# A decoder layer on eight cores: router scratch in PSUM, adjoining weight rows per partition, loads and orders rearranged

## The chip, the cores and the metric

The kernel runs on the 8 cores of one Trainium2 chip. Each core works on two sequences of the batch of 16 on its own; no core waits for another. The metric is the device time in microseconds of the slowest core; lower is better.

## The reference, cut to what matters

```python
x = _layernorm(x + _L0_attn_ref(x, ...))                    # linear attention (elu + 1 features), FFN 256 -> 1024 -> 256
x = _layernorm(x + _L0_xattn_ref(x, ctx_1024, ctx_1024, ...))   # differential cross attention, 375 context rows
x = _layernorm(x + _L0_ffn_ref(x, ...))                     # causal attention, then a mixture of 8 experts:
...
        h = _rmsnorm(x, ln2_w).reshape(-1, HID)
        logits = jnp.einsum('th,eh->te', h, gate_w)
        rprobs = jax.nn.softmax(logits.astype(jnp.float32), axis=-1)
        topw, topi = jax.lax.top_k(rprobs, TOPK)            # TOPK = 2 of E = 8
        topw = topw / jnp.sum(topw, axis=-1, keepdims=True)
        wfull = jnp.zeros((T, E), jnp.float32).at[jnp.arange(T)[:, None], topi].set(topw)
        for e in range(E):
            w1 = w13[e, :FFN]
            w3 = w13[e, FFN:]
            g = jax.nn.silu(h @ w1.T) * (h @ w3.T)
            out = out + jnp.einsum('tf,hf->th', g, w2[e]) * wfull[:, e:e + 1]
```

x is (16, 112, 256), the context (16, 375, 256), all float32. Every expert is computed for every token, and the router's weights (wfull) pick two of them per token.

## The kernel before, in words

A core calls its two sequences A and B (u = 0 and 1). Each goes through linear attention and its FFN (`linear`), keys and values of the context (`keys`), row maxima of the scores (`maxima`), scores and values (`softmax`), the end of the cross attention (`tail`), causal attention with the router (`causal`) and the experts (`gates`). Products run on TensorE in float32, or in two float32r parts (high and low) where many columns pass: the scores, and experts 3 to 7.

The order of the work on each engine is written out. `MERGE` has a string per engine whose letters say from which of the ways (k and K keys, l and L linear, m maxima, s softmax, r and R tail and causal, g experts, p splitting of expert weights, t high and low parts of h2) the next step comes. `timetable` turns this into `ORDER`; with times of arrival in `ARRIVES` it also decides how many filler matmuls (`warm`, L1365, product of the identity with itself) go into TensorE's planned gaps. Steps are named as in the text: A.kept is the step "kept" of sequence A. Each engine works its list in order, and semaphores order the engines among themselves.

**Loads.** SyncE's queue issues x[0], the query and key part of w_qkvT (512 KB), half of the proj pieces, x[1], the value part (256 KB), w_outT, the rows of biases spread over 112 partitions (ROW, 805 KB), B1, ROPE, w1T, w2T, five late weights, then experts as their slots come free. ScalarE's queue issues the other proj pieces, the context of A, WkT and WvT, and later the context of B. `chunked` puts row c * 128 + p of a weight into partition p, so a partition gets two separate rows of DRAM. The context's row k * 125 + p goes to partition p. TensorE waits for the loads at L1370 (x), at the first projection (qk0), at the value product, and at A.ctxT0 (L1390, transposes of the context).

**Router.** `causal` on VectorE copies the eight logits of a token from PSUM to SBUF (lg_sb, L1266), takes the negated maximum (lmax, L1269), compares each logit with each (gt L1272, eq L1274, both into CMP, 64 values per token in SBUF), breaks ties by index (tie, L1277, times the constant TRI), adds (ahead, L1280), sums to a place (place, L1283), compares the place with 2 (top, L1286), multiplies the exponentials by that (kept, L1290), sums (total, L1293), inverts (rtotal, L1296) and scales (weights, L1299, into WF). All these read and write SBUF.

**Experts.** 16 units m0 to m15: m0 to m2 are experts 0 to 2 for A, m3 and m4 experts 2 and 1 for B, m5 to m14 the halves of experts 3 to 7 for both sequences jointly (pairs j0 to j4), m15 expert 0 for B. A unit has up matmuls (L1356), tanh on ScalarE (th, L914), HG (hg, L1325) and GU (gu, L1330) on VectorE, down matmuls (L1716, or L1757 for the joint ones) and an accumulation (acc, L1317). For each pair ScalarE rounds the raw weights to a high part in three pieces (hi0 to hi2, L941) and GpSimd subtracts it from the raw weights for the low part (lo0 to lo2, L806, 128x1024 each). h2_hi (L924, ScalarE) and h2_lo (L1305, VectorE) do the same for the activations; m5's up matmuls wait for both sequences' h2_lo.

The down matmuls of even and odd early units go to PSUM banks 0 and 1 of the pair PS, the joint ones to banks 0, 1 or 2, 3. A's logits are in bank 1, B's in bank 3.

## Time and profile before

| | us |
|---|---|
| median of 3 runs (lowest, highest) | 249.42 (249.34, 249.94) |
| the profiled execution | 250.55 |
| span of its slowest core, core 4 | 248.8 |
| span of its fastest core, core 3 | 240.0 |
| TensorE busy on core 4 | 227.3 |
| VectorE busy | 145.2 |
| ScalarE busy | 107.8 |
| GpSimd busy | 79.5 |

The span runs from the first to the last instruction of a core. The page describes the slowest core; cores and stretches can be looked at one by one. Engines in the rows: PE is TensorE's matmul, PEld its weight load, DVE VectorE, ACT ScalarE, POOL GpSimd, and SPq or ACTq a queue that issues DMAs. A group of rows says in brackets how long the engine sat idle before it and what ended that.

### The profile page before, as it was taken

How to read it: one execution, taken by the hardware profiler on the slowest of the kernel's cores; microseconds unless marked ns; L12 is line 12 of the kernel's file. 1: busy time of each engine (PE TensorE's matmuls, PEld its weight loads, DVE VectorE, ACT ScalarE, POOL GpSimd, SP SyncE). 2: the span in 40 equal slices, each digit the busy share in tenths (PEclk: the TensorE clock that was granted, in tenths of full speed). 3: DMA queues.
4: the chain of work that ended last, by engine and by line, in shares of the span. 5: the costliest groups of instructions: out<-in, count | busy, mean ns of one | idle time of the engine just before them, and what ended most of it. 6: DMA issues, size and time to landing. Idle time of an engine off the chain costs nothing.

```text
span 248.8 us, 4401 instructions; the slowest of 8 cores (240.0 to 248.8 us)
## 1 busy us (share of the span) xinstructions
PE 227.3 (91%) x1770; PEld 186.5 (75%) x1770; DVE 145.2 (58%) x311; ACT 107.8 (43%) x197; POOL 79.5 (32%) x107
## 2 busy tenths in 40 slices
PE   7596999998999999999899999999929999999992
PEld 7556879966886666777555676778929999999981
DVE  0001437046797956999537543764999555546544
ACT  0222444634317876536785623462160125657210
POOL 8502003014000120004225635221966003898302
PEclk9866899999999999999999999999986999999999
DMA  6899410000071970250004300000000496300001
GB/s 125 234 205 344 124 59 0 4 0 1 4 211 42 279 229 3 79 176 0 4 0 133 122 3 0 0 3 0 0 0 3 134 293 210 126 3 0 3 0 37
DMA packets 8412, 19.86 MB, mean 80 GB/s; under 512 B 1450, under 2 KB 5720, under 8 KB 7368
## 3 DMA queue, kind: packets, MB, share of 16 engines
q1 hardware_dynamic: 6896, 18.25, 24.9%
q10 hardware_dynamic: 1496, 1.33, 2.1%
q8 instruction: 14, 0.23, 0.4%
q14 instruction: 6, 0.05, 0.1%
HBM read 19.35 MB, written 0.23 MB: 79 GB/s over the span
## 4 chain that ended last, share of the span: by engine, by line
PE 68%; DVE 13%; DMA 7%; POOL 6%; issue 2%; ACT 2%; ACTq 1%; POOLq 0%; DVEq 0%
PE psum L1356 34%; DMA CTX_RAW<-in_ctx 7%; PE psum L1559 5%; PE psum L1757 5%; PE psum L1716 4%; PE psum L1584 4%; PE psum L1597 4%; DVE SM L1290 3%; PE psum L1516 3%; PE psum L1647 2%; POOL SMX L724 2%; PE psum L1370 1%; PE psum L1626 1%; POOL SM L724 1%; POOL big L771 1%
## 5 line engine op out<-in xcount | busy, mean ns | idle before, releaser
L1149 DVE TENSOR_REDUCE MX<-psum 112x1 f32<-112x375 f32 x64 | 31.1, 538 | 1.9 <-PE psum L1559 1.6
L903 ACT ACTIVATE STAGE<-psum 125x448 f32<-125x448 f32 x48 | 23.7, 544 | 11.8 <-PE psum L1584 11.0
L1356 PE MATMUL psum<-QHL,WH 128*128 128x224 f32 x160 | 27.6, 277 | 0.0
L1356 PEld LDWEIGHTS psum<-TT,FF_RAW 128*128 128x128 f32 x192 | 24.3, 201 | 1.7 <-issue 1.0
L1356 PE MATMUL psum<-TT,FF_RAW 128*128 128x112 f32 x192 | 25.2, 285 | 0.0
L1356 PEld LDWEIGHTS psum<-QHL,WH 128*128 128x128 f32 x160 | 24.4, 192 | 0.1
L722 POOL TENSOR_TENSOR SM<-SM,EPSV 112x1 f32<-112x1 f32 x10 | 1.9, 189 | 66.6 <-DVE SM L1033 57.8
L1559 PE MATMUL psum<-KS,QS 128*112 128x376 f32 x64 | 20.5, 377 | 0.1
L914 ACT ACTIVATE TH<-psum 128x448 f32<-128x448 f32 x16 | 8.7, 542 | 27.4 <-PE psum L1356 27.4
L1325 DVE SCALAR_TENSOR_TENSOR HG<-TH,psum 128x448 f32<-128x448 f32 x16 | 9.9, 619 | 17.9 <-ACT TH L914 17.8
L1365 PE MATMUL psum<-ident 128*128 128x128 f32 x112 | 18.0, 308 | 1.6 <-POOL ident L682 1.6
L1584 PE MATMUL psum<-QS,KS 128*125 128x448 f32 x48 | 17.9, 412 | 0.7 <-ACT STAGE L903 0.7
L1365 PEld LDWEIGHTS psum<-ident 128*128 128x128 f32 x112 | 16.3, 219 | 2.8 <-POOL ident L682 1.6
L806 POOL TENSOR_TENSOR KS<-LATE_RAW,WH 128x1024 fp32r<-128x1024 f32 x6 | 14.1, 2365 | 3.1 <-ACT WH L941 3.1
L1559 PEld LDWEIGHTS psum<-KS,QS 128*112 128x112 f32 x64 | 10.6, 175 | 4.8 <-DVE MX L1149 2.4
L1356 PE MATMUL psum<-TT,IN_RAW 128*128 128x112 f32 x96 | 13.9, 301 | 0.0
L1356 PEld LDWEIGHTS psum<-TT,IN_RAW 128*128 128x128 f32 x96 | 13.3, 215 | 0.6 <-issue 0.5
L1356 PE MATMUL psum<-QHL,KS 128*128 128x224 f32 x48 | 13.2, 274 | 0.0
L1597 PE MATMUL psum<-STAGE,XV 125*32 125x112 f32 x384 | 12.5, 263 | 0.0
L1584 PEld LDWEIGHTS psum<-QS,KS 128*125 128x125 f32 x48 | 8.5, 185 | 4.6 <-ACT STAGE L903 3.2
L782 POOL TENSOR_TENSOR big<-big,SM 112x448 f32<-112x448 f32 x8 | 7.6, 953 | 13.2 <-DVE SM L1241 13.2
L1597 PEld LDWEIGHTS psum<-STAGE,XV 125*32 125x32 f32 x384 | 8.7, 109 | 4.0 <-ACT STAGE L903 2.1
(228 smaller groups left out, 508.3 us busy)
## 6 DMA issues: line engine op xcount, KB each, us to landing
FF_RAW<-in_w13P SPq DMA_DIRECT2D x3, 1024.0 KB, 5.9
LATE_RAW<-in_w13P SPq DMA_DIRECT2D x3, 1024.0 KB, 5.8
IN_RAW<-in_w13P SPq DMA_DIRECT2D x2, 1024.0 KB, 8.1
LATE_RAW<-in_e_w2P SPq DMA_DIRECT2D x3, 512.0 KB, 6.9
FF_RAW<-in_w1T SPq DMA_DIRECT2D x1, 1024.0 KB, 15.1
FF_RAW<-in_w2T SPq DMA_DIRECT2D x1, 1024.0 KB, 17.0
KV_RAW<-in_e_w2P SPq DMA_DIRECT2D x2, 512.0 KB, 7.5
CTX_RAW<-in_e_w2P SPq DMA_DIRECT2D x2, 512.0 KB, 9.5
```

Of the source, the lines that this page charges most:

```text
L806: pool.tensor_tensor(low, raw, high.bitcast(F32), ALU.subtract).then_inc(w_lo, 1)
L903: act.activation(PT[g % 2][:, kc, :], SB[u][c][k % len(SB[u][c])][0:KT, 0:G * S], ACT.Exp).then_inc(pt_sb, 1)
L914: act.activation(TH[q % 2][:], PM[:, 2 * (q % 2), 0:EC * S], ACT.Tanh, scale=0.5).then_inc(tanh_sb, 1)
L1149: dve.tensor_reduce(MX[:, h:h + 1], MB[u][h % 3][0:S, 0:SK], AX, ALU.max, negate=True).then_inc(mx, 1)
L1325: dve.scalar_tensor_tensor(HG[q % 2][:], TH[q % 2][:], 1.0, gate, ALU.add, ALU.mult).then_inc(hg_sb, 1)
L1356: ins = pe.matmul(o, l, r, start=(t == 0), stop=(t == len(parts) - 1))
L1365: pe.matmul(PM[:, 3, 0:P], ident[:], ident[:], start=True, stop=True)
L1559: pe.matmul(MB[u][h % 3][0:S, 0:SE], qs[:, g, j, :], KS[u][:, c, g, :], start=True, stop=True).then_inc(s_ps, 1)
L1584: pe.matmul(banks[k % len(banks)][0:KT, 0:G * S], KS[u][:, c, g, kc * KT:(kc + 1) * KT], QS[n % 2][:, g].rearrange("p j q -> p (j q)"), st ...
L1597: ins = pe.matmul(PM[Q * j:Q * (j + 1), 3, g * S:(g + 1) * S], XV[u][:, kc, at:at + Q], PT[g % 2][:, kc, j * S:(j + 1) * S], start=(kc == ...
L1716: ins = pe.matmul(PS[0:S, down_bank(q, u), 0:D], GU[q % 2][:, f * S:(f + 1) * S], weights[:, f, :], start=(f == 0), stop=(f == EC - 1))
L1757: ins = pe.matmul(PS[0:S, down_bank(q, u), 0:D], g, w, start=(h == 0 and n == 0), stop=(h == 1 and n == len(steps) - 1))
```

## The change

- Router: `other` reads the logits in PSUM; the results of eq, tie, ahead, place, top and kept go into the logits' own PSUM bank, at columns that no logit uses. gt's result (GREATER) stays in SBUF. Sixteen steps as before.
- Because that bank is in use until the weights are done, TensorE's m1.down0 waits for A's weights and the first joint down (m5) for B's; before, m0.down0 had A.lg ahead of it in the plan and m5's waited for B's logits to be copied.
- `adjoining` puts rows 2p and 2p + 1 of a weight into partition p, one run of DRAM per partition, for w_qkvT (one load of 768 KB for two), w_outT, w1T, WkT, WvT, WqT, WpT, f_wqkvT and f_woT. The context's rows 3p to 3p + 2 go to partition p. To match, transposes take every second feature (`c::DC`), except h2T (`blocks=True`), as the experts' weights and the gate stay in blocks.
- SyncE's queue: x[0], w_qkvT, x[1], proj, w_outT, B1, ROPE, ROW, w1T, w2T and the rest. The wait for the value part is gone.
- Four warm-up pairs for six behind the first transposes.
- New `MERGE` strings for all engines and new `ARRIVES`. Of what the text speaks of: VectorE's order becomes ... m0.hg, m0.gu, A.tie, A.ahead, A.place, A.top, A.kept, m1.hg, m1.gu, A.total, B.rca, A.rtotal, B.ca, B.x4, A.weights, m0.acc0, B.h2n, m2.hg, A.h2_lo, B.lg_sb, m2.gu, B.lmax, B.gt, B.eq, m1.acc0, B.h2_lo, m3.hg, B.tie ... (before: ... m1.hg, A.place, B.x4, m1.gu, B.h2n, A.top, A.kept, A.total, A.rtotal, B.lg_sb, B.lmax, A.weights, m0.acc0, B.gt, B.eq, m2.hg, m2.gu ..., with A.h2_lo ahead of m1.hg and B.h2_lo behind m3.gu). ScalarE's becomes ... m1.th, B.cpv_sb, j0.hi1, B.caT_sb, B.ss2, m2.th, B.h2T_sb, A.h2_hi, B.el, B.h2_hi, m3.th, j0.hi2, j1.hi0, m4.th, j1.hi1 ... (before, j0.hi2 came ahead of B.cp0). TensorE's start becomes A.xT, A.qk0, B.xT, A.qk1 to A.qk3, A.v, B.qk0, B.qk1, A.kf0, A.kf1, A.qf0, A.ctxT0 ... (before, A.qf0 came after A.ctxT0). GpSimd's list changes at one place near the start.

```diff
-                stages += [(f"m{p}.down0", "PE", .89, f"m{p}.gu", *free, *([] if p else ["A.lg"])), (f"m{p}.down1", "PE", .89)]
+                stages += [(f"m{p}.down0", "PE", .89, f"m{p}.gu", *free, *(["A.weights"] if p == 1 else [])), (f"m{p}.down1", "PE", .89)]
...
-ARRIVES = {"A.xT": 4.0, "A.qk0": 6.4, "A.qk1": 7.3, "A.qk2": 8.2, "A.qk3": 9.1, "A.kf0": 10.5, "A.v": 11, "B.xT": 9.7, "A.ctxT0": 13, "A.xk0": 15,
-           "A.xv0": 16, "A.wo": 18, "A.x_bias": 21, "A.h0": 23, "A.w2_0": 27, "A.xq0": 32, "lam0": 28, "init": 9.7, "A.v_sb": 9.7}
+ARRIVES = {"A.xT": 4.0, "A.qk0": 6.2, "B.xT": 6.4, "A.kf0": 9, "A.ctxT0": 10, "A.xk0": 11.5, "A.xv0": 11.5,
+           "A.wo": 12.5, "A.x_bias": 17, "A.h0": 18.5, "A.w2_0": 23, "A.xq0": 27, "lam0": 28, "init": 9.7, "A.v_sb": 9.7}
...
-        CMP = [b[0:S, H * S:H * S + 3 * E * E].rearrange("p (k e f) -> p k e f", k=3, e=E) for b in big]
+        GREATER = [b[0:S, H * S:H * S + E * E].rearrange("p (e f) -> p e f", e=E) for b in big]
...
+        def adjoining(ap):
+            return ap.rearrange("(p c) n -> p (c n)", c=DC)
+
         def load_ctx(engine, b):
-            engine.dma_start(CTX, io["ctx"][b].rearrange("(k p) d -> p k d", p=KT)).then_inc(ctx_loaded, 16)
-
-        w_qkv = chunked(io["w_qkvT"])
+            engine.dma_start(CTX_RAW[0:KT, 0:KC * D], io["ctx"][b].rearrange("(p k) d -> p (k d)", k=KC)).then_inc(ctx_loaded, 16)
...
-            sp.dma_start(W["w_qkvT"][:, :, 0:2 * D], w_qkv[:, :, 0:2 * D]).then_inc(attn_loaded, 16)
-
+            sp.dma_start(IN_RAW[:, 0:DC * 3 * D], adjoining(io["w_qkvT"])).then_inc(attn_loaded, 16)
+            sp.dma_start(X[1][:], io["x"][1, :, :]).then_inc(x_loaded[1], 16)
             load_proj(sp, range(4))
-            sp.dma_start(X[1][:], io["x"][1, :, :]).then_inc(x_loaded[1], 16)
-            sp.dma_start(W["w_qkvT"][:, :, 2 * D:3 * D], w_qkv[:, :, 2 * D:3 * D]).then_inc(v_loaded, 16)
-            sp.dma_start(W["w_outT"], chunked(io["w_outT"])).then_inc(out_loaded, 16)
+            sp.dma_start(IN_RAW[:, DC * 3 * D:DC * 4 * D], adjoining(io["w_outT"])).then_inc(out_loaded, 16)
+            sp.dma_start(B1[:], io["b1"]).then_inc(rows_loaded, 16)
+            sp.dma_start(ROPE[:], io["rope"]).then_inc(rows_loaded, 16)
...
-            act.dma_start(W["WkT"], chunked(io["WkT"])).then_inc(wk_loaded, 16)
-            act.dma_start(W["WvT"], chunked(io["WvT"])).then_inc(wv_loaded, 16)
+            act.dma_start(KV_RAW[:, 0:DC * D], adjoining(io["WkT"])).then_inc(wk_loaded, 16)
+            act.dma_start(KV_RAW[:, DC * D:2 * DC * D], adjoining(io["WvT"])).then_inc(wv_loaded, 16)
...
-                other = lg.unsqueeze(1).to_broadcast([S, E, E])
+                other = PS[0:S, 2 * u + 1, 0:E].unsqueeze(1).to_broadcast([S, E, E])
...
+                bank = PS[0:S, 2 * u + 1, :]
+                order = bank[:, E * E:3 * E * E].rearrange("p (k e f) -> p k e f", k=2, e=E)
+                place, top, kept = (bank[:, k * E:(k + 1) * E] for k in range(1, 4))
                 yield f"{AB[u]}.gt"
-                step(dve.tensor_tensor(CMP[u][:, 0], other, mine, ALU.is_gt))
+                step(dve.tensor_tensor(GREATER[u], other, mine, ALU.is_gt))
                 yield f"{AB[u]}.eq"
-                step(dve.tensor_tensor(CMP[u][:, 1], other, mine, ALU.is_equal))
+                step(dve.tensor_tensor(order[:, 0], other, mine, ALU.is_equal))
                 yield f"{AB[u]}.tie"
                 settle()
-                step(dve.tensor_tensor(CMP[u][:, 2], CMP[u][:, 1], TRI[:], ALU.mult))
+                step(dve.tensor_tensor(order[:, 1], order[:, 0], TRI[:], ALU.mult))
                 yield f"{AB[u]}.ahead"
                 settle()
-                step(dve.tensor_tensor(CMP[u][:, 1], CMP[u][:, 0], CMP[u][:, 2], ALU.add))
+                step(dve.tensor_tensor(order[:, 0], GREATER[u], order[:, 1], ALU.add))
...
                 dve.wait_ge(s.el_sb, n)
-                step(dve.tensor_tensor(small(u, 112, E), small(u, 136, E), small(u, 120, E), ALU.mult))
+                step(dve.tensor_tensor(kept, small(u, 136, E), top, ALU.mult))
...
-                warm(6)
+                warm(4)
...
+                            if q == 1:
+                                pe.wait_ge(causal_step[0], CAUSAL_STEPS)
...
-                                pe.wait_ge(s.lg_sb, 2)
+                                pe.wait_ge(causal_step[1], CAUSAL_STEPS)
```

## Rows read from the trace of the kernel before

**Rows 1.** Spans of the cores: span and mean granted TensorE clock
```profile
core 3: 240.0 us, clock 0.981
core 4: 248.8 us, clock 0.959
...
core 6: 245.4 us, clock 0.968
```
**Rows 2.** Timeline of core 4, start: start us, us, engine, line, operation [idle before]
```profile
4.32 0.58 ACTq L614 DMA_DIRECT2D CTX_RAW<-in_ctx  x1
...
20.80 0.89 PE L1390 MATMUL psum<-ident,CTX_RAW 125*128 125x125 f32 x3 [2.57 <-DMA CTX_RAW<-in_ctx]
```
**Rows 3.** Timeline of core 6, start
```profile
19.32 0.54 PE L1390 MATMUL psum<-ident,CTX_RAW 125*128 125x125 f32 x3 [0.57 <-DMA CTX_RAW<-in_ctx]
```
**Rows 4.** Timeline of core 3, start
```profile
6.30 1.59 PE L1356 MATMUL psum<-TT,IN_RAW 128*128 128x112 f32 x12
...
8.77 0.42 PE L1370 MATMUL psum<-ident,X 112*128 112x112 f32 x2 [0.88 <-DMA X<-in_x]
...
10.79 1.12 PE L1356 MATMUL psum<-IN_RAW,TT 128*112 128x256 f32 x4 [0.42 <-DMA IN_RAW<-in_w_qkvT]
...
13.89 0.48 PE L1390 MATMUL psum<-ident,CTX_RAW 125*128 125x125 f32 x3
...
23.36 1.51 PE L1356 MATMUL psum<-CTXT,KV_RAW 128*128 128x376 f32 x4
```
**Rows 5.** The page's 40 slices of 6.2 us: granted clock, GB/s
```profile
PEclk9866899999999999999999999999986999999999
...
GB/s 125 234 205 344 124 59 0 4 0 1 4 211 42 279 229 3 79 176 0 4 0 133 122 3 0 0 3 0 0 0 3 134 293 210 126 3 0 3 0 37
```
**Rows 6.** DMA issues of core 4: queue, count, KB each, us to landing
```profile
IN_RAW<-in_w_qkvT SPq DMA_DIRECT2D x1, 512.0 KB, 4.7
...
KV_RAW<-in_WkT ACTq DMA_DIRECT2D x1, 256.0 KB, 18.7
```
**Rows 7.** Stretch table of core 4: busy us (instructions) of each engine, clock, DMA
```profile
37.30:165.00 127.70, 122.91 (x1053) 91.92 (x1052) 86.06 (x202) 69.99 (x141) 31.20 (x51) 1.00 0.20 63
```
**Rows 8.** Timeline of core 4, router and first experts
```profile
174.95 4.66 POOL L806 TENSOR_TENSOR KS<-LATE_RAW,WH 128x1024 fp32r<-128x1024 f32 x2
...
176.52 3.80 PE L1356 MATMUL psum<-TT,IN_RAW 128*128 128x112 f32 x32
179.57 2.34 POOL L806 TENSOR_TENSOR KS<-LATE_RAW,QS 128x1024 fp32r<-128x1024 f32 x1
...
184.18 0.62 DVE L1330 SCALAR_TENSOR_TENSOR GU<-HG,psum 128x448 f32<-128x448 f32 x1
...
184.70 1.04 ACT L941 ACTIVATE WH<-LATE_RAW 128x1024 fp32r<-128x1024 f32 x1
184.72 1.68 DVE L1277 TENSOR_TENSOR big<-big,TRI 112x64 f32<-112x64 f32 x1
...
184.86 3.76 PE L1716 MATMUL psum<-CTX_RAW,GU 128*112 128x256 f32 x8 [4.53 <-DVE GU L1330]
...
188.41 4.98 PE L1356 MATMUL psum<-TT,FF_RAW 128*128 128x112 f32 x32
...
193.22 1.89 PE L1716 MATMUL psum<-CTX_RAW,GU 128*112 128x256 f32 x8
```
**Rows 9.** Single lines on core 4: ns min/median/max, first and last start us
```profile
L1290 DVE TENSOR_TENSOR SM<-SM x2: 151/3889/7627, 174.3 to 191.3; 112x8 f32<-112x8 f32 x2
...
L1305 DVE TENSOR_TENSOR QHL<-TT,QHL x2: 382/383/384, 169.5 to 192.5; 128x224 fp32r<-128x224 f32 x2
...
L1370 PEld LDWEIGHTS psum<-ident,X x12: 139/142/230, 3.7 to 90.1; 112*128 112x128 f32 x12
```
**Rows 10.** Timeline of core 3, down matmuls behind the router
```profile
176.57 3.47 PE L1716 MATMUL psum<-CTX_RAW,GU 128*112 128x256 f32 x8 [4.53 <-DVE GU L1330]
...
184.40 1.76 PE L1716 MATMUL psum<-CTX_RAW,GU 128*112 128x256 f32 x7 [0.81 <-DVE GU L1330]
```

More of the change, by code:

```diff
@@ L270, in gate_stages @@
             if p in JOINT:
-                stages += [(f"m{p}.down0", "PE", .71, f"m{p}.glo", f"j{pair(p)}.lo2", *free), (f"m{p}.down1", "PE", .71)]
+                stages += [(f"m{p}.down0", "PE", .71, f"m{p}.glo", f"j{pair(p)}.lo2", *free, *(["B.weights"] if p == JOINT[0] else [])), (f"m{p}.down1", "PE", .71)]
             else:
-                stages += [(f"m{p}.down0", "PE", .89, f"m{p}.gu", *free, *([] if p else ["A.lg"])), (f"m{p}.down1", "PE", .89)]
+                stages += [(f"m{p}.down0", "PE", .89, f"m{p}.gu", *free, *(["A.weights"] if p == 1 else [])), (f"m{p}.down1", "PE", .89)]
         if q < len(UNITS):
@@ L1298, in causal @@
                 settle()
-                step(dve.tensor_scalar(WF[:, :, u], small(u, 112, E), small(u, 146), None, ALU.mult))
+                step(dve.tensor_scalar(WF[:, :, u], kept, small(u, 146), None, ALU.mult))
                 assert count[0] == CAUSAL_STEPS, count
@@ L1365, in warm, with transposes @@
                     pe.matmul(PM[:, 3, 0:P], ident[:], ident[:], start=True, stop=True)
-            def transposes(src, u, bank, done):
+            def transposes(src, bank, done, blocks=False):
                 for c in range(DC):
-                    ins = pe.transpose(bank[:, c * S:(c + 1) * S], src[:, c * P:(c + 1) * P], ident[0:S, 0:S])
+                    features = slice(c * P, (c + 1) * P) if blocks else slice(c, D, DC)
+                    ins = pe.transpose(bank[:, c * S:(c + 1) * S], src[:, features], ident[0:S, 0:S])
                 ins.then_inc(done, 1)
@@ L1486, in linear @@
                 pe.wait_ge(s.at_sb, u + 1)
-                transposes(AT[u], u, PS[:, 2 * u], s.atT_ps)
+                transposes(AT[u], PS[:, 2 * u], s.atT_ps)
                 yield f"{AB[u]}.wo"
@@ L1494, in linear @@
                 pe.wait_ge(s.x1_sb, u + 1)
[L1495 removed]
+                transposes(X1[u], PS[:, 2 * u], s.x1T_ps)
                 for f in range(FC):
@@ L1520, in linear @@
                 pe.wait_ge(s.x2_sb, u + 1)
-                transposes(X2[u], u, PS[:, 2 * u], s.x2T_ps)
+                transposes(X2[u], PS[:, 2 * u], s.x2T_ps)
                 for m in range(2):
@@ L1612, in tail @@
                 pe.wait_ge(tail_sb, n * 4 - 1)
-                transposes(A1, u, PS[:, 2 * u], tail_ps)
+                transposes(A1, PS[:, 2 * u], tail_ps)
                 yield f"{AB[u]}.wp"
```

51 lines of the change are left out of this document (24 added, 27 removed).

## The prediction

> **What bounds the kernel now.** I read the spans of all cores first: core 4, the slowest, takes 248.8 us, core 3 240.0 and core 6 245.4 with the same program [rows 1]. The time is the slowest core's, so what does core 4 do that core 3 doesn't? The timeline of the start answers it. TensorE reaches the first transposes of the contexts (A.ctxT0, L1390) at 20.80 on core 4 after 2.57 us without work, at 19.32 on core 6 after 0.57, at 13.89 on core 3 without a wait [rows 2 to 4]. Core 6 is 5.43 behind core 3 there and 5.4 at the end; core 4 is 6.9 behind there and 8.8 at the end. So nothing later gives a late load back: it goes into the span one for one. The rest of core 4's lag is clock: slices 1 to 4 of the page (counted from 0) show 0.8, 0.6, 0.6, 0.8 of full speed, part of it at the 1.2 GHz level, after those gaps [rows 5].
>
> The context (375 KB) is issued on ScalarE's queue at 4.32 and is there at 20.80: 23 GB/s, while the core moves 205 to 234 in all. WkT, behind it, takes 18.7 us to land [rows 2, 5, 6].
>
> Between 37.3 and 165 us TensorE is busy 122.91 of 127.7 us [rows 7]: loads have nothing to give there.
>
> The second place is the router, near 180 us, where the page's clock dips again (slices 29 and 30). VectorE starts A.kept (L1290, 112x8 elements, both inputs in SBUF) at 174.3 and needs 7.63 us for it; B's needs 0.15 at 191.3 [rows 9]. During the long one GpSimd runs three subtractions (L806) back to back, from 174.95 to 181.91. GU of unit 2 is queued on VectorE behind it, and TensorE, done with m3.up at 180.32, waits for GU until 184.86: 4.53 us. Its clock has fallen by then: the next eight down matmuls take 3.76 us, against 1.89 at 193.22, the next 32 up matmuls 4.98 against 3.80 [rows 8]. Core 3 loses 4.53, then 1.58 (3.47 against 1.89), then 0.81 in one more wait for GU [rows 10].
>
> **The router's operands in PSUM.** The small VectorE instructions keep their number. What changes is that gt, eq, tie, ahead, top and kept no longer read SBUF alone. The trace says that this is enough: GU itself reads one operand from PSUM and one from SBUF and takes its 0.62 us at 184.18 with an L806 running, while B.tie (L1277, two SBUF operands) stretches to 1.68 half a microsecond later [rows 8]. I cost all of them at the short 0.15 to 0.23.
>
> But the new order moves an operation with two SBUF inputs, A.h2_lo (L1305, 0.38 us, today at 169.5, before any L806), behind B.h2n and m2.hg, right into the L806s, and m2.gu stands behind it [rows 9]. It needs A.h2_hi, which ScalarE now runs after B.h2T_sb, so about when m3.up starts (176.5). By then GpSimd has lo0 and lo1 of the first pair ready; lo2 isn't, as its hi2 now comes after m3.th. How long does VectorE wait? A.kept found all three high parts ready and waited for all three L806s. B.tie started at 184.72 with one L806 running and the next one's high part (L941, 184.70, 1.04 us) unfinished, and got in between them at 186.4 [rows 8]. I read this as a queue by readiness: VectorE waits for what GpSimd had ready before it. Then A.h2_lo waits for lo0 and lo1 until 179.6 and ends at 180.0; B.lg_sb 0.15 and m2.gu 0.62 follow to 180.8, and TensorE waits 0.5 instead of 4.53. The Trainium skill (SBUF — State Buffer, section "SBUF: two separate sides") says that GpSimd and a VectorE instruction with two SBUF inputs share a port pair under an exclusive lock, held for a whole instruction by whichever started first. By that rule alone A.h2_lo would get in at the first boundary, about 177.3, and TensorE would not wait: 0.5 us better. The trace agrees with the lock and not with one instruction as its length: 7.63 us spans three.
>
> B.h2_lo comes at about 181.7 and lo2 can't start before its hi2 ends, near 182. If it loses that race it costs 2.35 us and m3.gu is done near 186.5, when m4.up ends: covered. Without the cover, up to 2 us.
>
> Gain on core 3: 4.0 of wait, 1.6 of clock, 0.8 of the second wait: 6.4 us; on core 4 4.0 + 1.9 + 1.2 = 7.1. TensorE's new waits, m1.down0 on A.weights and m5.down on B.weights, cost 0: A.weights stands right behind B.x4 on VectorE, 0.6 us after B.cwo, and between B.cwo and m1.down0 TensorE has 24 of the up matmuls of which 32 take 3.80, so 2.8 us. What is queued behind the wait is B.h2T, which needs the later B.h2n anyway. With that cover gone it would cost under 0.6.
>
> **The loads.** Adjoining rows make one packet of two, or of three for the context: w_qkvT 128 packets of 6 KB where 512 were, each context 125 of 3 KB for 375 of 1 KB, WkT, WvT and w_outT 128 for 256. On SyncE's queue x[1] is moved from behind four proj loads to ahead of them, but behind all of w_qkvT (768 KB). From 4.32 to 20.80 SyncE's queue got x[1], the v part, w_outT, the rows and about w1T through, 992 packets against the context's 375: 2.6 to 1. At that ratio 125 packets let 330 through: the end of w_qkvT, x[1], the proj pieces, w_outT, 1.1 MB with the context, 5 us at 205 to 234 GB/s. So the context lands at 10 to 13 us, before TensorE wants it. Bounds by rows: 9 to today's 20.8.
>
> The first projection needs all of w_qkvT. Today 512 KB take 4.7 us to land on core 4 and core 3 starts it at 6.30 [rows 4, 6]; 256 KB more at 205 to 234 GB/s are 1.1 to 1.2 us, less what bigger packets save: 7.2, bounds 6.3 to 7.9. The warm-up, four pairs for six, ends before that and hides nothing. In return the waits for x[1] (0.88 on core 3) and for the v part (0.42) go [rows 4]: net -0.4. WkT is first used at 23.36 on core 3, about 18.5 in the new order; with the context there by 13, WkT and WvT follow by 16. ROPE and B1 now pass ahead of the rows load, with 18 KB: nothing. w1T and w2T stay in their places behind the same bytes; their first use is over 10 us after WkT's. If WkT were as late as today it would cost what rival A does.
>
> The transposes that take every second feature read the stationary operand with stride 2. No row shows such a load; a contiguous one takes 0.14 us [rows 9]. There are 28 of L1370 and 12 of L1390. I take 0, since the load runs beside a matmul of twice its length; above, 40 x 0.14 = 5.6 us if each doubled uncovered; below nothing, as the same elements are read.
>
> **The new order.** The work is the same; the program's own filler matmuls in gaps fall from 45 pairs to 39. TensorE lacks work for 4.8 us in the middle [rows 7], so the gain is under 4.8 and those fillers, and a worse fit of VectorE's chain could cost as much. I take 0, bounds -2 to +2.
>
> **The sum.** Core 3 today 240.0; start -0.4; router -6.4; and the slowest core will be one with slower loads than core 3's: +1.0 (0 to 6.9, today's lag). Span 234.2. The profiled execution took 250.55 for 248.8, 1.75 around the span: 235.95. The median of the runs, 249.42, is 1.13 under that execution: 234.8, which is 14.6 us or 5.9% less.
>
> **Rivals.**
> A, the contexts still land late. For it: 23 GB/s may be a limit of bytes and not of packets, and bytes, issue time and partitions stay. Against: the ratio above. The slowest core keeps its lag, but for 0.96 us of qf0 now ahead of the context, and gets the router's 7.1: 249.4 - 1.0 - 7.1 = 241.4. The Trainium skill (DMA: Bandwidth & Descriptors, section "Why a DMA increments its semaphore by 16 and not by 1") says a transfer runs on the largest number of engines up to 16 that divides its partitions: for 125 that is 5, before and after. An estimate by that page: 75 KB per engine at a sixteenth of 230 GB/s, shared in half, are 10.4 us, a landing near 15 and a time near 236. No row here shows the engines.
> B, A.h2_lo takes over A.kept's stall: it waits for three L806s, TensorE is idle 4.5 us again and the clock falls. For it the 7.63, against it hi2's new place. Router gain 2.5: 238.7.
> C, the change doesn't do what it says: the router still stretches, for a reason other than SBUF operands. The start alone gives 241.5. Against: GU at 184.18.
> D, slower, by the strided loads, where TensorE is the bound. From 14.6 / 40 = 0.37 us per transpose, 2.6 times a whole load of today, they eat the gain; at 0.5 the time is 234.8 + 40 x 0.5 = 254.8.
>
> **How the numbers follow.** Forecast 0.66 (232 to 237.5), A 0.14, B 0.10, C 0.05, D 0.03, better than 232 0.02. The range takes in A, C and the bounds of the middle: 231.5 to 241.5. About 0.3% is what a measurement of this kernel can tell from no change. Faster 0.96, same 0.01, slower 0.03.
>
> **What would show it.** Right: L1390 without a wait on all cores at 13.5 to 14.5, spans of the cores within 3 us, no halved clock after 10 us; the router's lines under 0.25 us; L1305 of A stretched to 3 to 4 us with TensorE idle under 1 us before m2.down. Wrong: L1390 still ends a DMA wait after 15 (A); a wait for GU of over 3 us (B); weight loads of L1370 and L1390 well over 0.14 us (D); TensorE idle over 7 us from 37 to 165.

## The result, and the profile after

The changed kernel takes 239.55 us in the median (237.46 to 242.56, 4 runs); the kernel before, run beside it, 249.38. The ratio is 0.9577, 95% interval 0.9511 to 0.9642: 4.2% faster. The forecast was 234.8 with a range of 231.5 to 241.5, so the time lies in the range and 4.75 us above the forecast. Some executions of any kernel run in a slower state (the 242.56 is counted as one): medians and ranges here are over all executions, the ratios and their intervals leave the slow ones out. The profiled execution is the one of 242.56; in it core 3 lost more clock than in the other three, so cores are compared below by their own starts.

The spans of the cores, after (span and mean granted TensorE clock):

```profile
core 0: 232.5 us, clock 0.998
core 1: 235.8 us, clock 1.000
...
core 3: 240.8 us, clock 0.978
```

The best core, at 232.5, is 0.7 us under what the sum has before its term for the slowest core (240.0 - 0.4 - 6.4 = 233.2); the spread is wider than that term of 1.0. The 40 slices of the page after, which describes core 3:

```profile
PEclk9795899999999999999999999999999999999999
...
GB/s 120 248 242 307 177 33 1 3 0 1 4 0 152 132 386 116 3 261 3 1 3 0 258 6 0 3 0 0 3 0 3 131 391 195 73 3 0 3 0 38
```

Against [rows 5], the dip at the router is gone; the dip at the start is not.

**The router.** Timeline of core 0, from A's last steps to B's (start us, us, engine, line; in brackets the idle time before and what ended it):

```profile
156.57 0.17 DVE L1293 TENSOR_TENSOR psum<-SM,psum 112x8 f32<-112x8 f32 x1
...
166.12 4.66 POOL L806 TENSOR_TENSOR KS<-LATE_RAW,WH 128x1024 fp32r<-128x1024 f32 x2
167.37 3.66 DVE L1308 TENSOR_TENSOR QHL<-TT,QHL 128x224 fp32r<-128x224 f32 x1 [0.53 <-ACT QHL L924]
...
171.03 0.60 DVE L1333 SCALAR_TENSOR_TENSOR GU<-HG,psum 128x448 f32<-128x448 f32 x1
...
171.69 1.98 PE L1721 MATMUL psum<-CTX_RAW,GU 128*112 128x256 f32 x8 [0.21 <-DVE GU L1333]
...
172.35 0.39 DVE L1308 TENSOR_TENSOR QHL<-TT,QHL 128x224 fp32r<-128x224 f32 x1
...
173.51 3.72 PE L1359 MATMUL psum<-TT,FF_RAW 128*128 128x112 f32 x32
...
173.77 2.37 POOL L806 TENSOR_TENSOR KS<-LATE_RAW,QS 128x1024 fp32r<-128x1024 f32 x1 [2.99 <-ACT QS L941]
```

These answer to [rows 8, 9]. A.kept (L1290 before, L1293 now) takes 0.17 us for 7.63. A.h2_lo (L1308) is the one that stretches now, over the rest of the first subtraction and all of the second, and TensorE waits 0.21 us for GU, not 4.53. The eight down matmuls behind that wait take 1.98 for 3.76, the 32 up matmuls 3.72 for 4.98: the clock no longer falls. But note where A.kept stands: at 156.57, 9.5 us before the first L806.

**The start.** Timeline of core 0, first projection and first context transposes:

```profile
7.84 0.70 PE L1359 MATMUL psum<-TT,IN_RAW 128*128 128x112 f32 x4 [1.64 <-DMA IN_RAW<-in_w_qkvT]
...
8.60 1.50 PE L1359 MATMUL psum<-TT,IN_RAW 128*128 128x112 f32 x12
...
14.28 0.52 PE L1394 MATMUL psum<-ident,CTX_RAW 125*128 125x125 f32 x3
...
20.12 1.51 PE L1359 MATMUL psum<-CTXT,KV_RAW 128*128 128x376 f32 x4
```

The same on core 4:

```profile
7.86 1.20 PE L1359 MATMUL psum<-TT,IN_RAW 128*128 128x112 f32 x4 [1.65 <-DMA IN_RAW<-in_w_qkvT]
...
9.22 2.77 PE L1359 MATMUL psum<-TT,IN_RAW 128*128 128x112 f32 x12
...
17.18 0.52 PE L1394 MATMUL psum<-ident,CTX_RAW 125*128 125x125 f32 x3
```

And on core 3:

```profile
8.33 1.17 PE L1359 MATMUL psum<-TT,IN_RAW 128*128 128x112 f32 x4 [2.65 <-DMA IN_RAW<-in_w_qkvT]
...
20.34 0.90 PE L1394 MATMUL psum<-ident,CTX_RAW 125*128 125x125 f32 x3 [3.81 <-DMA CTX_RAW<-in_ctx]
...
28.51 1.51 PE L1359 MATMUL psum<-CTXT,KV_RAW 128*128 128x376 f32 x4
```

Two things make cores late. Core 4 starts its projections with core 0, waits for no context, and is still 2.9 us later at L1394 and 3.1 at the end: its matmuls take 1.20 for 0.70 and 2.77 for 1.50, that is, they run at half speed. Cores 1 to 5 all do. Core 3 waits 3.81 us for the context besides, cores 5, 6 and 7 1.15 to 2.26, and on cores 3 and 7 the clock falls behind that wait (granted clock 0.66 and 0.57 from 16 to 24 us). So these two take 220.5 and 221.3 us from ctxT0 to the end, the other six 218.2 to 218.4. From the first product with the transposed context (A.xk0, the row at 20.12 on core 0) to the end all eight take 212.3 to 212.6: the whole spread of this execution arises before A.xk0, and from there a late start goes into the span one for one. What was forecast too well is how alike the starts would be. This last stretch also measures a change behind the start without the noise of the slowest core, and is used so below.

The middle, core 0, 37 to 157 us (columns as in [rows 7]):

```profile
37.00:157.00 120.00, 113.61 (x985) 84.17 (x984) 80.00 (x190) 65.09 (x133) 28.96 (x47) 1.00 0.18 67
```

TensorE lacks work for 6.4 us in 120. With the fillers counted as idle (90 matmuls and 12.8 us of them in [rows 7], 80 and 11.1 us here, so 40 pairs and not the 39 of the prediction) it is 17.5 us, against 17.6 before: the new order wins nothing large there, and loses nothing.

### The profile page after: what moved, and what is told of

Same layout as the page of the kernel before. It is cut to its first block, busy times and chain, and to the rows that moved or that the text cites. A ratio compares the mean times of both kernels' runs of the same rounds, so it can differ in the third digit from the quotient of the medians.

```text
span 240.8 us, 4372 instructions; the slowest of 8 cores (232.5 to 240.8 us)
## 1 busy us (share of the span) xinstructions
PE 220.3 (91%) x1756; PEld 181.8 (76%) x1756; DVE 134.9 (56%) x311; ACT 107.7 (45%) x197; POOL 79.7 (33%) x107
## 4 chain that ended last, share of the span: by engine, by line
PE 66%; DVE 13%; DMA 7%; issue 6%; POOL 5%; ACT 2%; ACTq 1%; POOLq 0%; DVEq 0%
PE psum L1359 35%; DMA CTX_RAW<-in_ctx 7%; PE psum L1762 5%; PE psum L1721 4%; PE psum L1562 4%; DVE MX L1149 4%; PE psum L1600 3%; PE psum L1587 3%; PE psum L1650 3%; PE psum L1374 2%; PE psum L1519 2%; POOL SMX L724 1%; PE psum L1629 1%; DVE QS L1144 1%; POOL SM L724 1%
## 5 line engine op out<-in xcount | busy, mean ns | idle before, releaser
L1359 PEld LDWEIGHTS psum<-TT,FF_RAW 128*128 128x128 f32 x192 | 22.8, 192 | 1.6 <-issue 1.0
L1359 PE MATMUL psum<-TT,FF_RAW 128*128 128x112 f32 x192 | 23.8, 276 | 0.0
L1587 PE MATMUL psum<-QS,KS 128*125 128x448 f32 x48 | 18.5, 424 | 0.2
L1359 PE MATMUL psum<-TT,IN_RAW 128*128 128x112 f32 x96 | 14.8, 311 | 2.7 <-DMA IN_RAW<-in_w_qkvT 2.7
L1368 PE MATMUL psum<-ident 128*128 128x128 f32 x98 | 15.0, 300 | 1.6 <-POOL ident L682 1.6
L1359 PEld LDWEIGHTS psum<-TT,IN_RAW 128*128 128x128 f32 x96 | 14.0, 224 | 3.1 <-DMA IN_RAW<-in_w_qkvT 2.8
L1368 PEld LDWEIGHTS psum<-ident 128*128 128x128 f32 x98 | 13.6, 212 | 2.7 <-POOL ident L682 1.6
L806 POOL TENSOR_TENSOR KS<-LATE_RAW,WH 128x1024 fp32r<-128x1024 f32 x6 | 14.2, 2380 | 0.7 <-ACT WH L941 0.7
L837 ACT ACTIVATE KS<-psum,ONEROW 128x752 fp32r<-128x752 f32 x8 | 7.1, 884 | 14.8 <-PE psum L1359 14.7
## 6 DMA issues: line engine op xcount, KB each, us to landing
FF_RAW<-in_w1T SPq DMA_DIRECT2D x1, 1024.0 KB, 17.5
```

The costliest lines, as they stand in the source:

```text
L806: pool.tensor_tensor(low, raw, high.bitcast(F32), ALU.subtract).then_inc(w_lo, 1)
L1359: ins = pe.matmul(o, l, r, start=(t == 0), stop=(t == len(parts) - 1))
L1368: pe.matmul(PM[:, 3, 0:P], ident[:], ident[:], start=True, stop=True)
L1587: pe.matmul(banks[k % len(banks)][0:KT, 0:G * S], KS[u][:, c, g, kc * KT:(kc + 1) * KT], QS[n % 2][:, g].rearrange("p j q -> p (j q)"), st ...
```

## The experiments

Theory P, from the prediction: the PSUM operands took the router's stall away. Rival O: the new order did, by moving A's router off the L806s. Theory Q: a VectorE instruction with two SBUF operands waits behind every GpSimd instruction that is ready. Theory S: the 4.75 us lie at the start, in a clock that the shorter warm-up no longer holds up and in a context that lands late. Rival T: the slowest of eight cores is late for something else each time. Each run was timed against the kernel before on its own chip, so runs of different chips are compared by their ratios. The router in SBUF, the loads as before, nine pairs and the context in two parts shared one chip (before 249.51); the changed kernel again, both repairs, the split w_qkvT and the early third piece another (250.05); the two runs with A's router late and the late second piece a third (250.63).

**Router's scratch back in SBUF, all else as changed.**

```diff
-        GREATER = [b[0:S, H * S:H * S + E * E].rearrange("p (e f) -> p e f", e=E) for b in big]
+        CMP = [b[0:S, H * S:H * S + 3 * E * E].rearrange("p (k e f) -> p k e f", k=3, e=E) for b in big]
...
-                place, top, kept = (bank[:, k * E:(k + 1) * E] for k in range(1, 4))
+                place, top, kept = small(u, 112, E), small(u, 120, E), small(u, 112, E)
```

> The changed kernel with the router's comparisons and sums back in SBUF (CMP and the small tile), everything else as changed: loads, orders, new waits. Theory P, the one of the prediction: the operands in PSUM take the stall away, so it returns here; one of A's steps (tie, ahead, top or kept) stretches to several us, TensorE waits for GU by 3 us or more, the time is 3 to 7 us over the changed kernel. Theory O: in the new order A's steps tie to kept run right behind m0.gu (155.6 to 156.7 us on core 0 of the changed kernel), 9 us before the first L806 (166.1), so the order alone has moved them away. Then A's lines stay under 0.25 us except beside an L782; only B's top and kept, at 174.5 and later, stretch (1.6 to 2.4 us each), under cover of m4.up and m3.down, and the time is within 0.7 us of the changed kernel's.

Measured: 238.94 us (238.64 to 239.91), ratio 0.9586 (0.9529 to 0.9642), in effect the changed kernel's 0.9577. In this order the PSUM operands gain nothing that the time shows. From A.xk0 to the end the eight cores take 213.1 to 213.3 us, so what they gain is 0.7 us. Timeline of core 1, B's router:

```profile
179.80 1.67 DVE L1288 TENSOR_SCALAR SM<-SM 112x8 f32<-112x8 f32 x1
...
181.50 2.27 DVE L1292 TENSOR_TENSOR SM<-SM 112x8 f32<-112x8 f32 x1
...
187.12 1.98 PE L1720 MATMUL psum<-KV_RAW,GU 128*112 128x256 f32 x8 [0.19 <-DVE GU L1332]
```

B's steps stretch again, since they do meet the L806s, but TensorE has its GU in hand and waits 0.19 us. A stretched instruction costs only what is queued behind it and due.

**The same router in its old place, with PSUM and with SBUF operands.** A.top, A.kept, A.total, A.rtotal and A.weights (and m0.acc0 behind them) go back behind B.h2n, right at the start of the L806s.

```diff
-    "mmmrmmrmmmmmmmmmrmrrmmmmmmrrrrrrrRrrrrrRrRRrRRRRRrrRRRrRRrRRRRrRRRRrRrRrRRggrrrrrggrRrRRrgRgtRgRRRgtgRRRgRRRggRRggggggggggggg"
+    "mmmrmmrmmmmmmmmmrmrrmmmmmmrrrrrrrRrrrrrRrRRrRRRRRrrRRRrRRrRRRRrRRRRrRrRrRRggrrrggRRRRrrrrrggtRgRRRgtgRRRgRRRggRRggggggggggggg"
```

> The changed kernel with five steps of A's router (A.top, A.kept, A.total, A.rtotal, A.weights, and m0.acc0 behind them) put back behind B.h2n in VectorE's order, where the kernel before had them: right at the start of GpSimd's subtractions. Their operands are in PSUM as in the changed kernel. If PSUM operands keep these steps off the shared port: A.kept stays at 0.17 us, A.h2_lo at 3.66 us, and TensorE waits for A.weights ahead of m1.down0 by 0.7 to 1.2 us; time within 1.2 us of the changed kernel, 239 to 240.5. If they do not: A.kept stretches to 5 us or more and the time is 4 us or more above the changed kernel.

> The same late places as in the run beside it, with the router's scratch back in SBUF as in the kernel before. If the operands' memory is what decides in this place: A.kept, at 165.5 while GpSimd's m0 sum (0.72 us) and then two subtractions (2.33 us each) are ready, stretches to about 5.2 us; A.weights comes after it, TensorE waits 4.5 to 5.5 us for it ahead of m1.down0, A.h2_lo is short (0.4 us), and the time is 3.5 to 5.5 us above the run with PSUM operands. If the operands' memory never mattered: both alike within 1 us.

Measured: 237.96 us (237.79 to 238.49), ratio 0.9505 (0.9469 to 0.9541), with PSUM operands; 247.6 (245.15 to 254.49), ratio 0.9817 (0.975 to 0.9883), with SBUF operands. By the ratios 7.8 us (0.0312 of 250.63) lie between two kernels that differ in where 64 and 8 numbers per row are kept. From A.xk0 to the end it is 212.9 to 213.1 us on seven cores with PSUM operands (214.1 on core 3) and 220.7 to 221.9 with SBUF operands, 8.3 us by the medians of the cores. Timeline of core 4 with PSUM operands:

```profile
164.56 0.72 POOL L789 TENSOR_TENSOR ACC<-X 112x256 f32<-112x256 f32 x1 [0.60 <-DVE XN L1259]
164.60 0.17 DVE L1293 TENSOR_TENSOR psum<-SM,psum 112x8 f32<-112x8 f32 x1
...
165.24 4.67 POOL L806 TENSOR_TENSOR KS<-LATE_RAW,WH 128x1024 fp32r<-128x1024 f32 x2
165.58 1.09 PE L1721 MATMUL psum<-KV_RAW,GU 128*112 128x256 f32 x4 [0.84 <-DVE WF L1302]
```

and with SBUF operands:

```profile
166.54 0.72 POOL L789 TENSOR_TENSOR ACC<-X 112x256 f32<-112x256 f32 x1 [0.60 <-DVE XN L1259]
166.58 5.30 DVE L1292 TENSOR_TENSOR SM<-SM 112x8 f32<-112x8 f32 x1
167.22 4.63 POOL L806 TENSOR_TENSOR KS<-LATE_RAW,WH 128x1024 fp32r<-128x1024 f32 x2
...
172.69 2.02 PE L1720 MATMUL psum<-KV_RAW,GU 128*112 128x256 f32 x4 [5.97 <-DVE WF L1301]
...
174.88 1.92 PE L1720 MATMUL psum<-KV_RAW,GU 128*112 128x256 f32 x4
```

In both, A.kept starts 0.04 us after GpSimd's L789. With SBUF operands it waits for that and for both L806s behind it: 5.30 us, as expected. TensorE's wait is 5.97 against 0.84, and the matmuls behind it take 2.02 and 1.92 for 1.09 and 1.03, so the clock's fall is paid on top; that part the expectation (3.5 to 5.5 us) left out. The kernel with PSUM operands came out at 237.96, below its expected 239 to 240.5, and its A.h2_lo took 2.60 us for an expected 3.66, as the L806s were further along when it came. The four kernels from A.xk0 to the end:

| A's router | in PSUM | in SBUF |
|---|---|---|
| early (as changed) | 212.3 to 212.6 | 213.1 to 213.3 |
| late (as before) | 212.9 to 214.1 | 220.7 to 221.9 |

So P and O are both true as mechanisms and don't add: either PSUM operands or the early place removes the stall, and the change does both.

**The third and the second weight piece moved.** One letter of ScalarE's order each: j0.hi2 ahead of A.h2_hi (the diff), and j0.hi1 behind B.h2_hi.

```diff
-    "RrRRRRRRRgRpRRgRtRtgppgpggggpgpgpggpgpggpgpgpgpgpgggggg",
+    "RrRRRRRRRgRpRRgRptRtgpgpggggpgpgpggpgpggpgpgpgpgpgggggg",
```

> One letter moved in ScalarE's order: the first half of the third weight piece (j0.hi2) comes before A.h2_hi, where ScalarE is idle, instead of after B.h2_hi and B's exponentials. So GpSimd's third subtraction (j0.lo2) has its inputs by 165 instead of 173.6. Theory Q (at the port that VectorE and GpSimd share, an instruction of VectorE with two SBUF operands waits behind every GpSimd instruction whose inputs are already there): A.h2_lo, 3.66 us in the changed kernel, stretches over the third one as well, to 5.8 to 6.2 us, and TensorE waits 2.3 to 2.7 us for m2's gu instead of 0.21. Rival O1 (VectorE gets its turn after one further GpSimd instruction at most, however many are ready): 3.66 us as before, TensorE's wait 0.2. Time: 0 to 2.5 us more.

> The counterpart of the early third piece: the first half of the second weight piece (j0.hi1) on ScalarE is moved from before B.caT_sb to behind B.h2_hi, so that GpSimd's second subtraction is not ready when A.h2_lo comes, and only the first one is running. Theory Q (VectorE waits behind the GpSimd instructions that are ready, and no others): A.h2_lo takes 1.2 to 1.7 us instead of 3.66, TensorE has no wait for m2's gu; later the pieces of j0 land 2 to 3 us later, which may put a wait of up to 2 us ahead of the first joint expert. Rival O1 (always one further instruction): A.h2_lo stretches to 3.66 us or over the next subtraction all the same.

Measured: 241.7 us and 237.05 us, one execution each. From A.xk0 to the end the eight cores take 216.0 to 216.5 us with the early third piece and 211.8 to 212.1 with the late second one, against the 212.3 to 212.6 of the changed kernel. The early third piece, core 0:

```profile
165.39 4.67 POOL L806 TENSOR_TENSOR KS<-LATE_RAW,WH 128x1024 fp32r<-128x1024 f32 x2
...
167.59 5.02 DVE L1308 TENSOR_TENSOR QHL<-TT,QHL 128x224 fp32r<-128x224 f32 x1 [1.48 <-ACT QHL L924]
170.01 2.35 POOL L806 TENSOR_TENSOR KS<-LATE_RAW,QS 128x1024 fp32r<-128x1024 f32 x1
...
173.27 3.27 PE L1721 MATMUL psum<-CTX_RAW,GU 128*112 128x256 f32 x8 [2.52 <-DVE GU L1333]
```

and the late second piece, core 0:

```profile
167.98 2.36 POOL L806 TENSOR_TENSOR KS<-LATE_RAW,WH 128x1024 fp32r<-128x1024 f32 x1
...
169.23 1.35 DVE L1308 TENSOR_TENSOR QHL<-TT,QHL 128x224 fp32r<-128x224 f32 x1 [0.53 <-ACT QHL L924]
```

The same VectorE instruction (A.h2_lo) takes 5.02, 3.66 and 1.35 us, and each time it ends 0.24 to 0.25 us after the last subtraction that GpSimd had ready: 172.61 against 172.36, 171.03 against 170.78, 170.58 against 170.34. The piece moved early cost TensorE 2.52 us and the clock behind it (3.27 for 1.98). It came 0.9 us late itself since ScalarE's A.h2_hi stood behind the moved piece, hence 5.02 and not the expected 5.8 to 6.2. With the late piece, TensorE's longest wait from 165 us on is 0.5 us: none ahead of the joint experts. Theory Q stands; that VectorE is let in after one further instruction, the rival in the expectations, does not.

**The loads as before, all else as changed** (queue order, split w_qkvT, blocks of rows; diff in its core):

```diff
-            engine.dma_start(CTX_RAW[0:KT, 0:KC * D], io["ctx"][b].rearrange("(p k) d -> p (k d)", k=KC)).then_inc(ctx_loaded, 16)
+            engine.dma_start(CTX, io["ctx"][b].rearrange("(k p) d -> p k d", p=KT)).then_inc(ctx_loaded, 16)
...
-                    features = slice(c * P, (c + 1) * P) if blocks else slice(c, D, DC)
+                    features = slice(c * P, (c + 1) * P)
```

> The changed kernel with the loads of before: two rows per partition apart (chunked), w_qkvT in two loads, x[1] behind proj, ROW ahead of B1 and ROPE, transposes of contiguous features; router in PSUM and the new orders stay. If the loads carry the start's gain as predicted (8.8 - 0.4 less the 1.0), the slowest core is 6 to 8 us over the changed kernel's forecast, about 242 to 243. If the larger first load has given most of that back (TensorE waits 1.6 to 2.7 us for w_qkvT in the changed kernel, and half of the cores then work at half speed to 14 us), the time is within 1.5 us of the changed kernel's 239.5. TensorE's first projection starts at 6.3 to 6.9, x[1] is waited for again.

Measured: 241.94 us (241.02 to 242.68), ratio 0.9698 (0.9639 to 0.9756). All that the change does to the loads is worth 3.0 us in the new order (0.9698 against 0.9577, of 249.5), though the two intervals just overlap (that of the changed kernel run again, 0.9493 to 0.9583, does not); the prediction had 8.2 for them (14.6 less the router's 6.4). The other 7.5 us against the kernel before are the router and the orders together, the start's order included; no run parts these. In this run's profile the first projections start early (5.77 to 6.41) but x[1] is waited for 1.8 to 2.8 us on every core and the v part up to 3.64, and the granted clock from 8 to 16 us is 0.51 to 0.79 on all eight, so a part of the 3.0 us is clock.

**Nine warm-up pairs; the context in two parts; both.**

```diff
-                    warm(4)
+                    warm(9)
```

```diff
-            engine.dma_start(CTX_RAW[0:KT, 0:KC * D], io["ctx"][b].rearrange("(p k) d -> p (k d)", k=KC)).then_inc(ctx_loaded, 16)
+            rows = io["ctx"][b].rearrange("(p k) d -> p (k d)", k=KC)
+            for part in (slice(0, 112), slice(112, KT)):
+                engine.dma_start(CTX_RAW[part, 0:KC * D], rows[part]).then_inc(ctx_loaded, 16)
```

> The changed kernel with nine warm-up pairs for four behind the first transposes, so that TensorE is busy until about 8.2 us instead of 6.1. Theory W: the 1.6 to 2.7 us without work ahead of the first projection let TensorE's clock fall on cores 1 to 5 of the changed kernel (four matmuls take 1.19 us there and 0.70 on cores 0, 6 and 7), which costs 2.9 us up to A.ctxT0 (17.18 on core 4 against 14.28 on core 0, with the same start of the projection). Then all cores start at full speed, A.ctxT0 without a late context is at 14.3 to 15.0 everywhere, the fast spans of 235.6 go to 233, and the median falls by 1.5 to 3 us; cores whose context lands late gain less. Rival: the slower matmuls come from the loads (operands still arriving), not from the gap: then the filler changes nothing or costs up to 1 us.

> The changed kernel with each context load cut by partitions into two, 112 and 13, semaphore and wait doubled. Theory E: a load of 125 partitions runs on few DMA engines, so each carries 75 KB of the 375; with 112 partitions the bulk spreads over all 16. Then no core waits for the context at A.ctxT0 (waits of 1.2 to 3.8 us on cores 3, 5, 6 and 7 of the changed kernel are gone), it lands 4 us or more earlier, WkT a little later, and the time falls by 1 to 3 us, the slowest core being one of those at 235.6. Rival: the landing is set by turns between the two queues and by the core's total rate; then the waits stay as they are and an extra issue on ScalarE's queue costs 0.4 us.

> The changed kernel once more, unedited, as the yardstick on the same chip for the two that follow it. Its median was 239.55 us, and the kernel with the router's scratch back in SBUF, which is otherwise the same, gave 238.94. Expected: 238.5 to 240. In its profile some cores should again run their first projections at half speed (4 matmuls in 1.2 us, not 0.70), and some, not always the same ones, should wait 1 to 4 us for the context ahead of their first context transposes.

> Both repairs of the start at once: nine pairs of filler matmuls instead of four between the first transposes and the first projection, and each context fetched as partitions 0 to 111 and 112 to 124. Alone, the nine pairs left no core at half speed but three cores waited 1.65 to 2.96 us for the context (slowest core 238.5, the others at 232.4 to 236.2); alone, the two-part context left no core waiting for it, but three ran at half speed. Theory S (the 4.75 us missing from the forecast lie in these two things at the start): every core starts its context transposes at 13.5 to 15.5 without a wait, no core has 4 first matmuls above 0.8 us, all spans come to 232 to 234 and the time to 235.0 to 236.5, 3 us below the changed kernel in the same call. Rival T (the slowest core of eight is late for something else each time, its middle or its last experts): the starts are clean, yet the spans still spread to 236 and the time stays at 238 or more.

The profiled executions of all of these, by core (first four matmuls "at half speed" where they take over 1.0 us; ctxT0 is the first L1394; the last stretch is from A.xk0 to the end), with the medians of the timed runs:

| kernel | first projection | at half speed | wait for the context | ctxT0 | last stretch | median us |
|---|---|---|---|---|---|---|
| changed | 6.87 to 8.52 | 5 cores | 4 cores, to 3.81 | 14.28 to 20.34 | 212.3 to 212.6 | 239.55 |
| changed, again | 6.74 to 8.08 | 1 core | 3 cores, to 2.26 | 13.18 to 17.43 | 212.3 to 213.6 | 238.2 |
| nine pairs | 7.57 to 8.52 | none | 3 cores, to 2.96 | 14.11 to 17.33 | 212.3 to 212.6 | 239.72 |
| context in two parts | 6.97 to 8.25 | 3 cores | none | 13.43 to 17.65 | 212.2 to 214.0 | 238.4 |
| both | 6.86 to 8.88 | none | 1 core, 0.65 | 13.20 to 15.32 | 212.3 to 218.5 | 237.72 |
| both, w_qkvT split | 6.08 to 7.15 | none | none | 12.51 to 15.15 | 212.3 to 214.0 | 235.51 |

The third column undercounts: cores 1 and 5 of the changed kernel run again and core 7 of the two-part context slow down behind their first four matmuls (8.1 to 8.3 us from the first projection to ctxT0; cores at full speed and without a wait take 6.3 to 6.5).

Ratios: nine pairs 0.9595 (0.9528 to 0.9662), two parts 0.9556 (0.9500 to 0.9611), changed again 0.9538 (0.9493 to 0.9583), both 0.9498 (0.9439 to 0.9556). Each repair removes its own row of trouble and leaves the other, and the maximum over eight cores then hardly moves: nine pairs, expected to give 1.5 to 3 us, gave none. Not one of the three repaired kernels is apart from the changed kernel by its interval. With nine pairs, core 5:

```profile
17.33 0.90 PE L1394 MATMUL psum<-ident,CTX_RAW 125*128 125x125 f32 x3 [2.96 <-DMA CTX_RAW<-in_ctx]
```

With the context in two parts, WkT, queued behind it on ScalarE's queue, shows the landing (KB each, us to landing), core 3:

```profile
KV_RAW<-in_WkT ACTq DMA_DIRECT2D x1, 256.0 KB, 8.4
```

against core 3 of the changed kernel:

```profile
IN_RAW<-in_w_qkvT SPq DMA_DIRECT2D x1, 768.0 KB, 7.1
...
KV_RAW<-in_WkT ACTq DMA_DIRECT2D x1, 256.0 KB, 18.3
```

Over the eight cores it is 8.1 to 10.3 us for 11.6 to 18.3, with the same bytes in the same queues. That 112 partitions are served by more of the transfer engines than 125 is the reason I take for it; no view here counts the engines, and what it does by itself that the load is now two transfers was not tested. The Trainium skill (DMA: Bandwidth & Descriptors, section "Why a DMA increments its semaphore by 16 and not by 1") says that a transfer uses the largest number of engines up to 16 that divides its partitions: 16 for 112, 5 for 125. The landings above agree with it.

Both repairs together gave 237.7, not the 235.0 to 236.5 of theory S. The starts up to ctxT0 are clean in the profile, and yet one core ends at 240.5. It is core 7, which reaches ctxT0 at 14.51 without a wait:

```profile
18.64 2.39 ACTq L619 DMA_DIRECT2D CTX_RAW<-in_ctx  x2
...
21.08 0.80 ACT L827 ACTIVATE CTXT<-psum 128x752 f32<-128x752 f32 x1 [2.11 <-issue]
22.02 2.85 PE L1361 MATMUL psum<-CTXT,KV_RAW 128*128 128x376 f32 x4 [1.51 <-ACT CTXT L827]
...
29.25 2.85 PE L1361 MATMUL psum<-CTXT,KV_RAW 128*128 128x376 f32 x4
```

The second repair brings this loss with it. B's context is issued on ScalarE just ahead of the copy of A's transposed context (CTXT, L827). One issue takes 0.29 to 0.32 us on the cores of the changed kernel; the two of the two-part context take 0.79 to 2.39 us, on core 7 the longest. The copy comes late by the difference, TensorE waits 1.51 us for it, and its granted clock is 0.50 from 24 to 32 us, the 1.2 GHz level: A.xk0 takes 2.85 us for 1.50. Core 6 waits 0.38 us there, keeps its clock and ends at 232.1. Two more of the seven executions have one core at 239.7 and 240.2, at mean clocks of 0.970 where core 7 here has 0.969; that they lost it in the same place is likely and not shown. The ratio of 0.9498 is without these three. Why two issues take 0.79 us on one core and 2.39 on another stays open, and the issue was not tried in another place. So rival T is true too, in part: with two causes of late cores removed, a third made one late. The first projection also still started anywhere from 6.86 to 8.88, with what is left of w_qkvT's landing in it.

**Both repairs, and w_qkvT in two loads, q and k columns first.**

```diff
-            sp.dma_start(IN_RAW[:, 0:DC * 3 * D], adjoining(io["w_qkvT"])).then_inc(attn_loaded, 16)
+            w_qkv = io["w_qkvT"].rearrange("(p c) n -> p c n", c=DC)
+            sp.dma_start(W["w_qkvT"][:, :, 0:2 * D], w_qkv[:, :, 0:2 * D]).then_inc(attn_loaded, 16)
             sp.dma_start(X[1][:], io["x"][1, :, :]).then_inc(x_loaded[1], 16)
+            sp.dma_start(W["w_qkvT"][:, :, 2 * D:3 * D], w_qkv[:, :, 2 * D:3 * D]).then_inc(v_loaded, 16)
...
-                    warm(4)
+                    warm(6)
```

> Two-part contexts, six pairs of fillers, and the input weights again in two loads, both with two adjoining rows per partition: the q and k columns first (512 KB), then x[1], then the v columns (256 KB). The changed kernel's one load of 768 KB let the first projection start at 6.9 to 8.5; with the old split and the old layout it started at 5.8 to 6.4. If what counts is how many bytes stand ahead of the first projection: start at 5.9 to 6.8 on every core, context transposes 1.0 to 1.5 us earlier than in the kernel with both repairs, time 234 to 235.5. If the start is not what sets the context transposes (the contexts land later than that, and the time is only moved into a wait for them): same time as the kernel with both repairs, with 1 us of wait ahead of the context transposes.

Measured: 235.51 us, ratio 0.9426 (0.9379 to 0.9474): below the interval of the changed kernel on the same chip (0.9493 to 0.9583), by 2.7 us of median. It beats both kernels. It is not clear of the kernel with both repairs (0.9439 to 0.9556), from which it differs in the split and in six pairs for nine, so what the split alone gives is not shown. It keeps the two-part context: core 7 waits 0.68 us for CTXT, loses 1.6 us to the clock behind that and is again the last. Timeline of core 3:

```profile
6.08 0.70 PE L1363 MATMUL psum<-TT,IN_RAW 128*128 128x112 f32 x4
...
12.51 0.52 PE L1398 MATMUL psum<-ident,CTX_RAW 125*128 125x125 f32 x3
```

and of core 2, where the next load in line is the late one:

```profile
12.46 1.97 PE L1363 MATMUL psum<-PD_RAW,HT 128*112 128x512 f32 x4 [1.56 <-DMA PD_RAW<-in_proj]
```

All eight spans of the profiled execution are 231.6 to 233.9.

## Why the prediction was right, and where not

**Right: where the time was.** A late start goes into the span, and the router's stall plus its clock was the second place. From ctxT0 to the end, core 3 before took 240.0 - 13.89 = 226.1 us and core 0 after 232.5 - 14.28 = 218.2; 0.88 of that is qf0, now ahead of ctxT0. That leaves 7.0 us, against 6.4 for the router and 0 for the order and the strides.

**Right: the queue by readiness.** A.h2_lo at 3.66 us (3 to 4 forecast), TensorE's wait 0.21 (0.5), B.h2_lo winning its race at 0.39. Two runs then moved the ready subtractions and the instruction's end with them. The Trainium skill (SBUF — State Buffer, section "SBUF: two separate sides") has the lock held for an instruction by whichever started first. By that alone the early third piece would have changed nothing; 5.02 us over three subtractions speak for the lock and against a turn at each boundary.

**Wrong in its reason: "What changes is that gt, eq, tie, ahead, top and kept no longer read SBUF alone."** True, and worth about 8 us in the old place, but 0.7 in the new one, where the order alone takes A's router out of the L806s' way. The gain of 6.4 was credited to one of two causes, each enough by itself.

**Wrong: "So the context lands at 10 to 13 us".** This is rival A on part of the cores: waits of 1.15 to 3.81 us on four of them, ctxT0 as late as 20.34. The ratio of packets, 2.6 to 1, was read as the rule by which two queues share; a third of the packets then changed the landing little, and splitting the same packets into 112 and 13 partitions changed it at once. The estimate from the 5 engines, a landing near 15, was the better guide; it stood beside the sum with 0.14.

**Wrong: the warm-up of four pairs "ends before that and hides nothing".** It hides nothing, but after it TensorE idles until w_qkvT lands (1.65 us on core 4), and five cores then run at half speed for some 6 us: 2.9 us on core 4 against core 0. With nine pairs no core did up to ctxT0, in two kernels of eight cores each.

**Mis-sized: the first projection at 7.2, bounds 6.3 to 7.9.** It was 6.87 to 8.52, over the bound on three cores. 768 KB took 5.6 us (core 6) to 7.2 (core 1) to land. The split load gives 6.08 to 7.15.

**Mis-sized: "the slowest core will be one with slower loads than core 3's: +1.0".** This is the term that carries the miss. The slowest spans of the three other executions are 235.7, 237.6 and 238.1: 3.2 to 5.6 us over the best core's 232.5. In the profiled execution, where it is 8.3, all of it arises before A.xk0, from the two causes above; no traces of the three others were kept. With both repaired the time was 237.72 and a third cause had come with the repair; with w_qkvT split as well the slowest core is at 233.9 and the time 235.51, 0.7 from the forecast, which was thus a sum for a kernel with clean starts. The term for what goes around the span held: 239.32 for a slowest core of 237.6 is 1.7, against 1.75.

**Right within its bounds: the transposes at stride 2.** Of L1394 and, with an unstrided and a strided use, of L1374 on core 0 after (ns min/median/max, first and last start us):

```profile
L1374 PEld LDWEIGHTS psum<-ident,XN x8: 140/168/219, 113.7 to 166.3; 112*128 112x128 f32 x8
...
L1374 PEld LDWEIGHTS psum<-ident,A x4: 195/207/214, 104.6 to 135.4; 112*128 112x128 f32 x4
...
L1394 PE MATMUL psum<-ident,CTX_RAW x12: 273/282/353, 14.3 to 49.7; 125*128 125x125 f32 x12
```

XN has four contiguous uses (h2T) and four strided ones, A only strided ones. The strided load takes 0.20 us for 0.14 [rows 9], the transposes of L1394 282 ns for 270 on core 3 before. The run with the loads as before, whose transposes are contiguous, takes 211.6 to 211.9 us from A.xk0 to the end on seven cores, 0.7 less than the changed kernel: that much the stride costs there at most, where 0 was taken. Rival D never came near. m1.down0 and m5.down show no wait of their own, as forecast. Rival C's 241.5 is a slip: its own sum, the forecast without the router's 6.4, gives 241.2.
